# Gathering edge rows once per tile of edges instead of once per pair of tile and block, with TensorE addressing the ring by register

### What is the reference?

```python
xn   = layernorm(x)                                   # 3125 x 256
seg  = dst * 8 + edge_type
sums = segment_sum(xn[src], seg)                      # 50000 edges
cnt  = segment_sum(1, seg)
mean = (sums / max(cnt, 1)).reshape(n, 8, 256)
x    = x + relu(einsum('nri,rio->no', mean, W) + xn @ W_root + bias)
x    = x + experts(layernorm(x))                      # top 2 of 8, hidden 1024, gelu
```

### What does the change do?

- The first stage writes the row numbers by tile (`row_idx`, 128 x 512), not by pair, and makes two new lists by pair: the number of tiles that must have come in (`tile_need`), and the tile's place in the ring (`tile_slot`).
- GpSimd gathers each of the 391 tiles once. The ring has 32 buffers, and a buffer is filled again once a number of sums is reached that holds for any spread of the block ends.
- SyncE waits for the gathers, two at a time, and counts the tiles in one semaphore.
- TensorE loads `tile_need` and `tile_slot` into registers every eight pairs, waits against the one and reads the ring at the other.
- W is loaded by ScalarE, two pieces ahead, no longer by SyncE.
- In the first stage some small products and steps move by one or two tiles.

```diff
-            RING, UNIT, HOTS, SUMS = 16, 2, 8, 4
+            UNIT, HOTS, SUMS = 2, 8, 4          # RING = 32
...
                 @block.sync
                 def _(sp):
-                    for n in range(PIECES):
-                        ...
-                        wait_from_first(sp, w_lo, n - 1)
-                        sp.dma_start(staged(n), source).then_inc(w_loaded[n % 2], 16)
+                    for t in range(0, ET, UNIT):
+                        n = min(UNIT, ET - t)
+                        sp.wait_ge(rows_in[t // UNIT % UNITS], 16 * (UNIT * (t // RING) + n))
+                        sp.sem_inc(tiles_in, n)
                 @block.gpsimd
                 def _(pool):
-                    for p in range(PAIRS):
-                        if p % UNIT == 0 and p >= RING:
-                            pool.wait_ge(summed, p - RING + UNIT)
+                    for t in range(ET):
+                        if t % UNIT == 0 and t + UNIT > RING:
+                            pool.wait_ge(summed, t + UNIT - RING + NT - 1)
                             pool.sem_inc(gather_clear)
                         pool.indirect_dma_start(
-                            out=gathered[:, p % RING, :], out_offset=None, in_=y_table[:, :],
-                            in_offset=bass.IndirectOffsetOnAxis(ap=row_idx[:, p:p + 1], axis=0),
-                        ).then_inc(rows_in[p // UNIT % UNITS], 16)
+                            out=gathered[:, t % RING, :], out_offset=None, in_=y_table[:, :],
+                            in_offset=bass.IndirectOffsetOnAxis(ap=row_idx[:, t:t + 1], axis=0),
+                        ).then_inc(rows_in[t // UNIT % UNITS], 16)
                 @block.scalar
                 def _(act):
+                    def load(n):
+                        wait_from_first(act, w_lo, n - 1)
+                        ...
+                        act.dma_start(staged(n), source).then_inc(w_loaded[n % 2], 16)
+                    load(0)
+                    load(1)
                     for n in range(PIECES):
                         act.wait_ge(w_loaded[n % 2], 16 * (n // 2) + 16)
                         nc.scalar.activation(w_part(n, 0), staged(n), ACT.Copy, scale=W_SCALE).then_inc(w_hi, 1)
+                        if n + 2 < PIECES:
+                            load(n + 2)
                 @block.tensor
                 def _(pe):
+                    def tiles_of(p):
+                        need = nc.values_load_multi_w_load_instructions(
+                            tile_need[0:1, p:p + UNROLL], engines=(ENG.PE,), ...)[1]
+                        slot = nc.values_load_multi_w_load_instructions(
+                            tile_slot[0:1, p:p + UNROLL], engines=(ENG.PE,), ...)[1]
+                        return need, slot
+                    tiles_needed = pe.alloc_register("tiles_needed")
                     for p in range(PAIRS):
+                        if p % UNROLL == 0:
+                            need, slot = tiles_of(p)
                         pe.wait_ge(hots_weighed, p + 1)
-                        if p % UNIT == 0:
-                            pe.wait_ge(rows_in[p // UNIT % UNITS], 16 * (UNIT * (p // RING) + min(UNIT, PAIRS - p)))
+                        pe.reg_alu(tiles_needed, need[p % UNROLL], 1, ALU.max)
+                        pe.wait_ge(tiles_in, tiles_needed)
                         wait_from_first(pe, added, p - SUMS + 1)
-                        pe.matmul(p_sum[p % SUMS][:, 0:D], hot_w[:, p % HOTS, :], gathered[:, p % RING, :],
+                        pe.matmul(p_sum[p % SUMS][:, 0:D], hot_w[:, p % HOTS, :],
+                                  gathered[:, ds(slot[p % UNROLL], 1), :].rearrange("p a d -> p (a d)"),
                                   start=True, stop=True).then_inc(summed, 1)
```

In the first stage:

```diff
+                        if t == 2:                # rows by tile: two products with an identity per 128 tiles
                             pe.wait_ge(spans_ready, 1)
+                            for c in range(EC):
+                                pe.matmul(p_edge[:, c * P:(c + 1) * P], src_h[:, c, :], ident_h[:], start=True, stop=False)
+                                mm = pe.matmul(p_edge[:, c * P:(c + 1) * P], typ_h[:, c, :], ident_h[:], start=False, stop=True)
+                            mm.then_inc(seg_made, 1)
...
                         if t == 12:
                             pe.wait_ge(dst_kept, 1)
-                            pair_columns((src_h, typ_h), seg_made)
+                            pair_columns((tile_h,), tile_made)
...
+                    def keep_tiles():
+                        dve.wait_ge(tile_made, 1)
+                        V.tensor_scalar(tile_need[:], p_edge[:, 0:PW], 1.0, None, ALU.add)
+                        V.tensor_copy(tile_int[:], p_edge[:, 0:PW]).then_inc(tile_kept, 1)
+                        dve.wait_ge(tile_kept, 1)
+                        V.tensor_scalar(tile_slot[:], tile_int[:], RING - 1, None, ALU.bitwise_and)
```

More of the change, by code:

```diff
@@ L121, in build @@
         weight = sb("weight", [P, PW], F32)
-        row_idx = sb("row_idx", [P, PW], U32)
+        row_idx = sb("row_idx", [P, EC * P], U32)
+        RING = 32
+        tile_need, tile_slot = sb("tile_need", [P, PW], I32), sb("tile_slot", [P, PW], I32)
         blk = sb("blk", [P, PW], I32)
@@ L154, in build @@
             typ_i = sb("typ_i", [P, EC, P], I32, s2)
-            dst_h, src_h, typ_h, off_h = (sb(n, [P, EC, P], F16, s2) for n in ("dst_h", "src_h", "typ_h", "off_h"))
+            dst_h, src_h, typ_h, off_h, tile_h = (sb(n, [P, EC, P], F16, s2) for n in ("dst_h", "src_h", "typ_h", "off_h", "tile_h"))
+            ident_h = sb("ident_h", [P, P], F16, s2)
+            tile_int = sb("tile_int", [P, PW], I32, s2)
             cnt_f = sb("cnt_f", [P, EC, P], F32, s2)
@@ L202, in build @@
             seg_made, row_kept = sem("seg_made"), sem("row_kept")
+            tile_made, tile_kept = sem("tile_made"), sem("tile_kept")
             diag_ready, ends_made, masks_ready = sem("diag_ready"), sem("ends_made"), sem("masks_ready")
@@ L291, in _ @@
                                        base=0, pattern=[[-1, P]], channel_multiplier=1).then_inc(consts_ready, 1)
+                    pool.affine_select(out=ident_h[:], in_=ones[:], compare_op=ALU.is_equal, fill=0.0,
+                                       base=0, pattern=[[-1, P]], channel_multiplier=1).then_inc(consts_ready, 1)
                     pool.memset(xs[:, NT - 1, :], 0.0).then_inc(pads_set, 1)
@@ L339, in pair_columns @@
                         mm.then_inc(made, 1)
-                    pe.wait_ge(consts_ready, 8)
+                    pe.wait_ge(consts_ready, 9)
                     turn(0)
@@ L348, in _ @@
                                 turn(t + 1)
-                        if t == 3:
+                        if t == 2:
                             pe.wait_ge(spans_ready, 1)
+                            for c in range(EC):
+                                pe.matmul(p_edge[:, c * P:(c + 1) * P], src_h[:, c, :], ident_h[:], start=True, stop=False)
+                                mm = pe.matmul(p_edge[:, c * P:(c + 1) * P], typ_h[:, c, :], ident_h[:], start=False, stop=True)
+                            mm.then_inc(seg_made, 1)
+                        if t == 4:
+                            pe.wait_ge(row_kept, 1)
                             pe.matmul(p_edge[:, 0:EC], lower[:], span[:], start=True, stop=True)
                             pe.matmul(p_edge[:, EC:2 * EC], ones[:], span[:], start=True, stop=True).then_inc(prefix_made, 1)
+                        if t == 6:
+                            pe.wait_ge(prefix_kept, 1)
+                            pe.wait_ge(diag_ready, 1)
+                            pe.matmul(p_edge[:, 0:2 * P], ones[:], edge_diag[:].rearrange("p a b -> p (a b)"),
+                                      start=True, stop=True).then_inc(ends_made, 1)
                         if t == 8:
@@ L362, in _ @@
                             pe.wait_ge(dst_kept, 1)
-                            pair_columns((src_h, typ_h), seg_made)
[L364 to L368, removed]
+                            pair_columns((tile_h,), tile_made)
                         if t == 15:
-                            pe.wait_ge(row_kept, 1)
+                            pe.wait_ge(tile_kept, 1)
                             pe.wait_ge(ends_counted, 1)
@@ L511, in find_begins @@
                             V.tensor_scalar(off_h[:, c, :], ones[:], offset[:, c:c + 1], None, ALU.mult)
+                            V.tensor_scalar(tile_h[:, c, :], ones[:], tile_no[:, c:c + 1], None, ALU.mult)
                     def pair_hots():
@@ L534, in keep_rows @@
                         dve.wait_ge(seg_made, 1)
-                        V.tensor_scalar(row_idx[:], p_edge[:, 0:PW], MID * R, None, ALU.add).then_inc(row_kept, 1)
+                        V.tensor_scalar(row_idx[:], p_edge[:, 0:EC * P], MID * R, None, ALU.add).then_inc(row_kept, 1)
+                    def keep_tiles():
```

(70 more changed lines are left out.)

### Where does the old version spend its time?

The page is one execution under the profiler, slowest core; times in us unless marked ns, Lnnn a source line. Parts: engine busy times, 40 slices in busy tenths (PEclk is TensorE's granted clock), DMA queues, the critical chain, the costliest instruction groups (busy, mean ns, idle before and its releaser), DMA issues. The chain is left out here.

```text
span 1185.0 us, 20155 instructions
## 1 busy us (share of the span) xinstructions
PE 902.5 (76%) x5615; PEld 603.3 (51%) x5615; DVE 725.4 (61%) x1862; ACT 352.6 (30%) x1036; POOL 568.7 (48%) x560
## 2 busy tenths in 40 slices
PE   5899992676666666676677676564699997999994
PEld 2455541344434434444444344453588776788783
DVE  4697762666656666666555554768466665566662
ACT  3232320001010010101100000650367676576772
POOL 1000002777777777777777775003244444344442
PEclk9999996666666676666566765556899999999997
DMA  6544441444444444444443333730033232233332
GB/s 209 212 163 160 178 168 63 140 141 143 146 138 145 137 145 138 144 145 140 144 125 106 105 105 102 245 105 0 19 51 51 47 49 48 37 51 48 49 49 24
DMA packets 69581, 130.79 MB, mean 110 GB/s; under 512 B 11291, under 2 KB 43827, under 8 KB 69351
## 3 DMA queue, kind: packets, MB, share of 16 engines
q0 software_dynamic: 30672, 69.11, 23.6%
q1 hardware_dynamic: 38102, 60.20, 15.0%
q10 hardware_dynamic: 704, 0.19, 0.1%
HBM read 89.71 MB, written 39.75 MB: 109 GB/s over the span
## 5 line engine op out<-in xcount | busy, mean ns | idle before, releaser
L730 POOL DMA_INDIRECT gathered<-y_table,row_idx x415 | 408.3, 984 | 320.6 <-POOLq L220 194.4
L748 PE MATMUL p_sum<-gathered,hot_w 128*128 128x256 f32 x830 | 369.3, 597 | 185.0 <-DVE hot_w L757 137.6
L748 PEld LDWEIGHTS p_sum<-gathered,hot_w 128*128 128x128 f32 x830 | 220.6, 293 | 333.5 <-DVE hot_w L757 242.5
L769 DVE TENSOR_TENSOR acc<-p_sum,acc 128x256 f32 x415 | 175.9, 424 | 219.5 <-PE p_sum L748 215.4
L1247 PE MATMUL p_h<-xe_h,w1h 128*128 128x128 f16 x896 | 175.9, 221 | 9.7 <-issue 6.6
L1247 PE MATMUL p_h<-xe_h,w1l 128*128 128x128 f16 x896 | 175.9, 221 | 0.0
L1247 PE MATMUL p_h<-xe_l,w1h 128*128 128x128 f16 x896 | 175.8, 221 | 0.0
L1258 PE MATMUL p_y<-w,h_h 128*128 x448 | 172.2, 385 | 2.7 <-DVE h_l L1319 2.7
L1208 ACT ACTIVATE h<-p_h,params 128x128 f32<-128x128 f32 x448 | 127.8, 368 | 97.9 <-PE p_h L1247 97.8
L757 DVE TENSOR_SCALAR hot_w<-iota_row,dst_rel,weight 128x128 f32<-128x128 f32 x415 | 147.1, 356 | 15.7 <-PEq L220 15.7
L330 PE MATMUL p_y<-wgh,xt 128*128 128x512 f16 x400 | 130.6, 389 | 6.4 <-DVE xt L468 3.6
(11 more groups left out here) (228 smaller groups left out, 923.6 us busy)
## 6 DMA issues: line engine op xcount, KB each, us to landing
y_table<-ystage SPq DMA_DIRECT2D x48, 512.0 KB, 2.6
wstage<-in_L_ffn_W SPq DMA_DIRECT2D x64, 256.0 KB, 2.8
gathered<-y_table,row_idx POOLq DMA_INDIRECT x415, 2.8
out<-acc SPq DMA_DIRECT2D x5, 640.0 KB
xn_table<-xn SPq DMA_DIRECT2D x5, 640.0 KB, 3.3
x_in<-in_x SPq DMA_DIRECT2D x4, 640.0 KB, 5.4
wg<-in_L_gnn_W SPq DMA_DIRECT2D x8, 256.0 KB, 6.5
xs<-in_x SPq DMA_DIRECT2D x1, 1280.0 KB
```

The lines of the kernel that those rows point to most:

```text
L730: pool.indirect_dma_start(out=gathered[:, p % RING, :], out_offset=None, in_=y_table[:, :], in_offset=bass.IndirectOffsetOnAxis(ap=row_idx ...
L748: pe.matmul(p_sum[p % SUMS][:, 0:D], hot_w[:, p % HOTS, :], gathered[:, p % RING, :], start=True, stop=True).then_inc(summed, 1)
L769: V.tensor_tensor(here, p_sum[p % SUMS][:, 0:D], here, ALU.add).then_inc(added, 1)
```

### How fast was the old version?

| what | before |
| --- | --- |
| time, median of 3 runs | 1187.63 us |
| the profiled execution: its own time / its span | 1186.74 / 1185.0 us |
| aggregation, first gather to last sum | 198.8 to about 737 us of the span |
| gathers: number, issue to landing | 415, 2.8 us (median) |
| mean granted TensorE clock, 250 to 600 us | 0.63 to 0.66 of full speed |
| busy in the window 400 to 600 us: TensorE / VectorE / GpSimd | 134.5 / 122.6 / 153.4 us of 200 |

### Faster or slower?

The kernel now needs 2.7% less time.

The kernel takes 1156.31 us after the change (median of 4 runs, 1151.51 to 1157.65) against 1187.51 us before: a ratio of 0.9726, 95% interval 0.9694 to 0.9759, so 31 us less. The forecast was 1159 us with a range of 1153 to 1177.

The account below looks back on a forecast made before the run. The prediction took GpSimd's gathers, one every 1.288 us, to bound the aggregation. From 1187.6 us it took 30.9 us for 24 fewer gathers and added 3 us of allowances: 1159.7, say 1159 us, range 1153 to 1177.

Parts of the forecast that it names:

- 24 x 1.288 us = 30.9 us: Aggregation: 391 gathers in place of 415, one every 1.288 us on GpSimd, take 30.9 us off its chain.
- the rest of the change brings none of the gain: Aggregation: only fewer gathers save time; W merely changes queue, and added work lies on engines with slack.
- VectorE's and TensorE's 415 pairs stay: Aggregation: both engines keep all 415 pairs, at about 0.9 and 0.89 us a pair, and wait for rows.
- The 2 us taken off the gain for TensorE's register loads: Aggregation: TensorE's need comes close to the 1.21 us allowed at the slow clock, so 2 us less gain.
- The price of 0.2 us a pair: Aggregation, TensorE: sixteen register loads every eight pairs cost an estimated 1.4 to 1.8 us, about 0.2 us a pair.
- the estimate of 0.75 to 1.22 us a pair: Aggregation: TensorE's need with register loads, from fast to slow clock, against 1.21 us allowed.
- the rival by which this work would make TensorE the pace: Aggregation: register work adds 0.6 us a pair, TensorE paces at 1.49 us, time about 1271 us; chance of slower 0.13.
- about 0.9 us a pair, W included: Aggregation: VectorE's busy time for each pair, with W counted, below the gathers' 1.288 us.
- the expectation of 1030 to 1085 us for that run: Whole kernel with half the gathers: the aggregation falls from 503 us to about 380 to 430 us.
- The 1 us for the tighter rule by which a ring buffer is filled again: Aggregation: the new ring bound leaves early gathers six tiles ahead of the sums, which may cost 1 us more.
- The first stage nearly paid for its new lists: First stage: shorter pair columns, 0.9 us a part, pay for the new products.
- the 3 us of allowances: Aggregation: 2 us for TensorE's register loads and 1 us for the new ring bound, added to the time.

### Why was the prediction right, and which of its terms were off?

- The main cause. GpSimd's gathers set the pace of the aggregation: it issues one, needs 983 to 984 ns for it, 0.30 us pass, and the next begins. The change takes the number from 415 to 391, and 24 x 1.288 us = 30.9 us was forecast for that. The time fell by 31.2 us, and GpSimd's busy and idle time in the stage by 31.4 us. Put back as gathers whose rows nobody reads, with all else as after, 24 gathers took 30.9 us of GpSimd, and the kernel took 1190.3 us. That shows the cause from both sides: the kernels with 415 gathers took 1187.5 to 1190.9 us, whatever else they had, and those with 391 took 1156.3 and 1157.2.
- That the rest of the change brings none of the gain was right. With the ring of 32 buffers and W on ScalarE's queue alone, in the kernel before, the time was 1190.9 us, 0.26% above before (0.12 to 0.40%) and not below it. The cause of these 3 us stays open.
- That VectorE's and TensorE's 415 pairs stay and don't matter for the result was right: both do the same work, in waits that shrank (VectorE's for TensorE from 215.4 to 182.8 us).
- The 2 us taken off the gain for TensorE's register loads did not show. With the same tiles as constants, without a register load or a wait against a register, the kernel took 1157.2 us against 1156.3. The price of 0.2 us a pair had no measured source: it was taken from gaps on VectorE, and the one of 0.71 us that was shown ends, by the trace, with a wait for TensorE's sum. And the estimate of 0.75 to 1.22 us a pair had its upper end from TensorE's slower passes, 1.02 us for a pair, which the trace shows in a stage where TensorE waits for rows. Once rows came fast enough, with half of the gathers left out, the granted clock rose from 0.68 of full speed to 0.97 over the stage, the mean pass fell from 571 to 420 ns, and TensorE, with all its register work, followed at 0.76 us a pair. So the rival by which this work would make TensorE the pace, at 1.49 us a pair, falls too.
- VectorE's "about 0.9 us a pair, W included" was mis-sized. It is what comes of adding up durations that overlap (366.8 us over 415 pairs); VectorE's busy time in the stage before was 316.7 us, 0.76 a pair. With half of the gathers left out VectorE set the pace itself, at just that: 0.76 us a pair. The forecast didn't suffer, because 0.9 us too lies below the gathers' pace; the expectation of 1030 to 1085 us for that run did, which took 964.0 us.
- The 1 us for the tighter rule by which a ring buffer is filled again did not show: the 75 waits that end with a sum are 0.305 us each, as long as those that end with nothing. That term was not tried by itself; it is read from the waits.
- The first stage nearly paid for its new lists, as forecast: TensorE's new products (0.9, 0.6 and 0.6 us) replace 1.8 us of old ones, VectorE gets 2.2 us more, and the first gather starts 0.3 us later.
- Where the forecast's 2.7 us above the measured median come from is open. By the fall from before to after, 31.2 us, the gathers were sized right and the 3 us of allowances were too much. By the rise when 24 gathers were put back, 34.0 us, they were sized 3 us too low, and the 3 us by which the ring and the queue alone slowed the kernel before would about cancel that. The four runs of after lie 6 us apart, so a forecast this close is in part luck.

### What carries over to other kernels?

Find the engine that works back to back through the stage, count its operations, and price the change by their number times the distance from start to start (984 ns busy, but 1.288 us apart here), not by busy time or by bytes. Then ask what the next limit is with the engines at the speed that they have when they are fed. For TensorE busy time a pair, read while it waited, was too high a floor (347.7 us over 415 pairs, 0.84 us, against 0.59 when fed), as its clock rose with the supply. For VectorE it was right (0.76 us both ways), once taken as the busy time of a stretch and not as a sum of durations that overlap. If the releaser of a wait changes its name in the trace, look whether the wait itself changed before a story is built on it.

### What did the runs show of the hardware that was not expected?

- A gather of 128 rows cost GpSimd 983 ns whether a row had 512 bytes (the 24 gathers put back) or 1024 (the 391 of after): halving the bytes did not lower its price. Whether the price goes by the number of rows is not shown, since every gather had 128. The Trainium skill says in "DMA: Bandwidth & Descriptors", section "SWDGE vs HWDGE vs iDMA", that for a DMA issued from GpSimd a processor core computes the bytes of the descriptors, the orders to the DMA engines, in software. The equal times agree with a price for making descriptors and not for moving bytes.
- TensorE's granted clock followed the supply of rows. With 1.29 us between gathers it was 0.64 of full speed over the stage before and 0.68 after; with the pairs of two tiles fed by each gather it was 0.97, 0.99 from 250 to 400 us, at 145.9 us busy of 150 on VectorE and 115.7 on TensorE. The median pass went from 631 to 379 ns. The mean over a stage lies between the two levels of 1.2 and 2.4 GHz since passes at either level stand in it: before the change four passes took 2.04 us at one place and 1.10 us at another, 5 us further on.
- Sixteen register loads for eight pairs, register arithmetic, a wait against a register and an address from a register on each pair left no trace in the time at a pace of 1.21 us a pair (1156.3 us, and 1157.2 with constants in their place), and still let TensorE follow at 0.76.
